# Cosine attention: the low halves of the normalised queries and keys are made on GpSimd and not on VectorE

**Profiler page.** How to read it: one execution, slowest core, us unless ns; L and a number is a source line. 1 busy time by engine, 2 the same in 40 slices (tenths; PEclk the granted TensorE clock), 3 DMA queues, 4 the chain that set the end, 5 groups by cost and what they waited for, 6 DMA issues and landing times.

```text
span 3243.6 us, 37525 instructions
## 1 busy us (share of the span) xinstructions
PE 2808.0 (87%) x12768; PEld 1637.4 (50%) x12768; DVE 2387.7 (74%) x4871; ACT 1368.5 (42%) x2551; POOL 631.5 (19%) x425
## 2 busy tenths in 40 slices
PE   3668899997899997989996989991479999999998
PEld 2545664454764444754444754440146556566564
DVE  6995788996688997687996685018876676776766
ACT  2734327744317754316772316545631221411313
POOL 2561001342001343000333000001000130400304
PEclk9988899998899999899998899995769999999999
DMA  5010000001000101000004000103020000000000
GB/s 163 1 47 1 1 1 17 24 14 50 1 1 10 27 18 50 1 1 7 24 21 67 1 1 7 27 21 108 1 30 1 1 14 1 5 9 1 14 1 14
DMA packets 57131, 65.11 MB, mean 20 GB/s; under 512 B 27414, under 2 KB 46347, under 8 KB 56305
## 3 DMA queue, kind: packets, MB, share of 16 engines
q1 hardware_dynamic: 56945, 62.75, 7.2%
HBM read 44.53 MB, written 9.19 MB: 17 GB/s over the span
## 4 chain that ended last, share of the span: by engine, by line
PE 55%; DVE 32%; ACT 5%; issue 5%; DMA 2%; POOL 1%; SPq 0%; DVEq 0%; ACTq 0%; POOLq 0%
PE psum L1881 14%; DVE arena L578 6%; PE psum L412 5%; PE psum L1081 4%; PE psum L1941 4%; PE psum L933 3%; PE psum L1195 3%; DVE arena L573 3%; PE psum L1099 3%; PE psum L913 2%; DVE arena L736 2%; PE psum L924 2%; PE psum L280 1%; DVE z_both L1608 1%; DVE arena L586 1%
## 5 line engine op out<-in xcount | busy, mean ns | idle before, releaser
L1881 PE MATMUL psum<-weights,arena 128*128 128x384 f16 x3072 | 535.1, 329 | 4.9 <-DVE arena L2237 3.9
L412 PE MATMUL psum<-arena,weights 128*128 128x512 f32 (+1 forms) x1024 | 524.8, 595 | 4.1 <-ACT arena L490 4.1
L490 ACT ACTIVATE arena<-psum,minus_scale 128x512 f32<-128x512 f32 x512 | 350.7, 686 | 217.9 <-PE psum L412 216.1
L2240 DVE SCALAR_TENSOR_TENSOR arena<-psum,arena 128x384 f32<-128x384 f32 x480 | 295.6, 616 | 194.6 <-PE psum L1881 184.6
L1881 PEld LDWEIGHTS psum<-weights,arena 128*128 128x128 f16 x3072 | 304.3, 99 | 194.1 <-issue 8.6
L633 POOL TENSOR_TENSOR arena<-arena 128x1024 f32<-128x1024 f32 x96 | 206.3, 2149 | 505.9 <-DVE arena L578 505.5
L257 POOL TENSOR_SCALAR shifted<-mean_var 128x4 f32<-128x4 f32 x40 | 9.8, 245 | 1308.8 <-DVE mean_var L234 1308.8
L2116 POOL TENSOR_TENSOR arena<-arena 128x512 f32<-128x512 f32 x112 | 147.4, 1319 | 510.0 <-ACT arena L2055 499.1
L578 DVE TENSOR_TENSOR_SCAN arena<-weights,arena 128x1026 f32<-128x1026 f32 x96 | 220.4, 2296 | 13.4 <-ACT weights L483 2.4
L412 PEld LDWEIGHTS psum<-arena,weights 128*128 128x128 f32 (+1 forms) x1024 | 166.4, 163 | 98.8 <-ACT arena L490 11.6
L402 PE MATMUL psum<-arena 128*128 128x512 f16 x512 | 195.0, 381 | 4.2 <-DMA arena<-arena 4.2
(11 more groups left out here) (346 smaller groups left out, 5201.2 us busy)
## 6 DMA issues: line engine op xcount, KB each, us to landing
arena<-arena SPq DMA_DIRECT2D x64, 128.0 KB, 2.3
arena<-head_inv SPq DMA_DIRECT2D x32, 256.0 KB, 3.4
weights<-in_qkv SPq DMA_DIRECT2D x2, 3072.0 KB, 15.4
weights<-gate_upT_kept SPq DMA_DIRECT2D x4, 1408.0 KB, 6.0
x_all<-in_x SPq DMA_DIRECT2D x4, 1024.0 KB, 12.1
weights<-in_cWkv SPq DMA_DIRECT2D x4, 1024.0 KB, 10.5
out<-x_all SPq DMA_DIRECT2D x4, 1024.0 KB, 4.4
weights<-downT_kept SPq DMA_DIRECT2D x4, 640.0 KB, 7.1
```

The costliest lines, as they stand in the source:

```text
L412: pe.matmul(psum[0:rows, 3 + turn % 2, :], value_and_ones(kt, hd), expd[:, i % 2, :], start=kt == 0, stop=kt == NT - 1).then_inc(pv2_done, 1)
L490: a.activation(expd[:, i % 2, :], psum[:, i % 3, :], ACT.Exp, bias=minus_scale[:, :], scale=SCALE / QK ** 2).then_inc(exp_done, 1)
L1881: last = pe.matmul(psum[:, n % PROJ_BANKS, 0:W3], zT_parts[:, of_z, c, k * P:(k + 1) * P], w_parts[:, c, e, of_w, :], start=c == 0 and j == 0,
L2240: step_ = v.scalar_tensor_tensor(qkv[:, k, :], src, router_w[:, k, e:e + 1], qkv[:, k, :], ALU.mult, ALU.add)
```

**Starting point.**

- median of three runs: 3245.88 us
- the profiled execution's own time: 3245.33 us
- its span: 3243.6 us
- PE busy in the span: 2808.0 us, 87%
- VectorE (DVE) busy: 2387.7 us, 74%
- ScalarE (ACT) busy: 1368.5 us, 42%
- GpSimd (POOL) busy: 631.5 us, 19%
- the first cosine stage, 472 to 514 us: PE busy: 40.99 of 42 us
- the same: DVE, ACT, POOL busy: 38.31, 33.74, 0.00 us
- the same: granted clock of PE: 1.00

**Computes.**

```python
def _L1_attn_ref(x, Wq, Wkv, Wo):
    # HEADS = 8, DIM_HEAD = 64, SCALE = 16.0, INNER = 512
    q = (x @ Wq).reshape(b, n, HEADS, DIM_HEAD).transpose(0, 2, 1, 3)
    kv = x @ Wkv
    k = kv[..., :INNER].reshape(b, n, HEADS, DIM_HEAD).transpose(0, 2, 1, 3)
    v = kv[..., INNER:].reshape(b, n, HEADS, DIM_HEAD).transpose(0, 2, 1, 3)
    q = _l2norm(q)
    k = _l2norm(k)
    logits = jnp.einsum('bhid,bhjd->bhij', q, k) * SCALE - SCALE
    p = jnp.exp(logits)
    row_sums = jnp.clip(p.sum(axis=-1, keepdims=True), EPS)
    out = jnp.einsum('bhij,bhjd->bhid', p, v) / row_sums
    out = out.transpose(0, 2, 1, 3).reshape(b, n, INNER)
    return out @ Wo
...
x = x + _L1_attn_ref(_layernorm(x, axis=-1), L1_attn_Wq, L1_attn_Wkv, L1_attn_Wo)
```

**Change tried.** The subtraction that makes the low half of a piece leaves VectorE's loop. GpSimd gets a loop of its own over the 16 pieces with the same subtraction, which waits for the scaled piece and for its high half and signals the same semaphore. It stands in GpSimd's program behind the norms of the stage and ahead of the loop over heads. GpSimd waits at the end until all 16 subtractions are through.

```diff
@@ in cosine_dve
                     v.tensor_tensor(x_unit[:, i % 4], psum[:, i % 4, :].rearrange("p (h x) -> p h x", h=CH),
                                     x_inv[:, i].unsqueeze(2).to_broadcast([P, CH, CD]), ALU.mult).then_inc(cx_scaled, 1)
-                if u >= 2:
-                    i = u - 2
-                    v.wait_ge(cx_high, i + 1)
-                    v.wait_ge(cx_scaled, i + 1)
-                    v.tensor_tensor(x_parts[:, i % 4, :, 1], x_unit[:, i % 4], x_parts[:, i % 4, :, 0],
-                                    ALU.subtract).then_inc(cx_split, 1)
                 for k in VALUES_AFTER.get(u - 1, []):
                     keep_values(k)
@@ a new function
+        def cosine_pool(g):
+            for i in range(UNITS):
+                g.wait_ge(cx_scaled, i + 1)
+                g.wait_ge(cx_high, i + 1)
+                g.tensor_tensor(x_parts[:, i % 4, :, 1], x_unit[:, i % 4], x_parts[:, i % 4, :, 0],
+                                ALU.subtract).then_inc(cx_split, 1)
+            g.wait_ge(cx_split, UNITS)
@@ in GpSimd's batch
                 norm_pool(g, n + 1)
                 norm_pool(g, n + 2)
+                cosine_pool(g)
                 loop_pool(g, True, scan)
```

**Outcome.** The edit hardly moved the run time (-0.17%).

| | before | after |
|---|---|---|
| median of 20 runs each | 3242.97 us | 3238.59 us |
| ratio, 95% interval | | 0.9983 (0.9976 to 0.9990) |
| span of the profiled execution | 3243.6 us | 3237.6 us |
| its own time | 3245.33 us | 3239.32 us |

The ratio is a gain of 5.5 us, with an interval of 3.2 to 7.8 us (0.10% and 0.24% of 3243); the medians differ by 4.4 us. The change makes the kernel a little faster; the forecast was a gain of 3.5 us and a time of 3242.4 us in a range of 3237 to 3248 us. The 20 times of either kernel lie in two groups some 5 us apart (before 3240.3 to 3241.5 and 3244.5 to 3247.2 us, after 3233.7 to 3236.3 and 3238.4 to 3241.2 us), and one execution of the changed kernel in a later set, 7384.34 us, stands outside all ratios.

A forecast was written before the change was run, and what follows sets the result against it. The matrix engine was taken to set the pace where the change acts, so only its tail stalls could come back. 3245.9 us less 3.5 us gave 3242.4 us, with a range of 3237 to 3248 us.

The forecast's parts named there:

- the matrix engine sets the pace: Cosine stages: the matrix engine turns one piece every 2.22 us mid-stage, and VectorE's subtraction is nearly always done early.
- a stall of 1.0 us a stage: Tail of each cosine stage: the matrix engine waits for piece 13's late subtraction, 4.0 us in all four stages.
- piece 13's low half would be there earlier: Stage tail: low half ready on GpSimd at about 509.95 against 510.77, giving back about 0.8 to 0.9 us a stage.
- mid-stage has room for 1.27 us: Mid-stage: a high half ending at 487.21 is turned at 490.24, 3.0 us for a 1.27 us instruction, no new stall.
- pace of 2.22 us: Middle of a cosine stage: time for the matrix engine to turn one piece, 488.02 to 490.24, projections between.
- the way to slower: GpSimd subtractions take some 2.5 us, 0.28 us over the pace; 3268 us in all, chance of slower 0.08.
- a possible drag on GpSimd: VectorE at work beside GpSimd, or the f16 operand and result, could make each GpSimd subtraction some 2.5 us.

**Why the prediction was right.**

The forecast was a gain of 3.5 us, all of it from four stalls of the matrix engine, one at the end of each of the four cosine stages; the timed runs gave 5.5 us (3.2 to 7.8). A stage turns 16 pieces of queries and keys, 0 to 15, and for each the low half is the subtraction that moved to GpSimd. Point by point:

**That the matrix engine sets the pace, and that only a stall of 1.0 us a stage can come back: right, and the main cause.** Before the change the matrix engine stood idle four times, 4.0 us in all, for the low half of piece 13 in the tail of each cosine stage. After it, its matmuls do not wait for a low half at all, and the four stages are shorter by 1.06, 1.07, 1.07 and 1.08 us, 4.28 us together. Nearly all of the 43.6 us of subtractions that left VectorE was work which nobody waited for; taking it away brought time only by making that one stall shorter.

**That piece 13's low half would be there earlier: right, with one term left out.** It was put at 0.8 to 0.9 us a stage, from a high half that ends when it did before, an instruction of 1.27 us on GpSimd and some signalling, 1.35 us together. The subtraction took 1.157 us and came 1.31 us behind the high half, signalling included, where VectorE's had come 2.17 us behind it: 0.86 us, as forecast. What the forecast put at nothing is VectorE's relief: with less to do it scaled piece 13 sooner, and the high half ended 0.81 us before the matrix engine began with piece 12, and not 0.61 us. These 0.20 us a stage are the 0.8 us between the 4.28 us of the four stages and the 3.5 us that were said. So the low half came 1.06 us earlier against the matrix engine's piece 12, and the whole stall went.

**That mid-stage has room for 1.27 us, because a high half is there 3.0 us before its piece is turned: right.** The changed kernel has no stall there. Even with each subtraction done twice on GpSimd, 2.35 us a piece, the matrix engine lost nothing from piece 3 to piece 12 of a stage. The narrow places were the two ends: 0.74 us of stall before piece 0 and 1.43 us before piece 13. The stage grew from 50.4 to 53.3 us, and the kernel was 7.5 us slower than before the change. The pace of 2.22 us holds for two steps of three; the third, with a value tile in it, takes 3.94 us (490.24 to 494.17 before the change), 2.79 us in the mean.

**That the way to slower would be a slow subtraction, some 2.5 us: did not come.** All 64 took 1.154 to 1.162 us. No row gave the 2.5 us, and the price put on it, every one of the 64 pieces late by what exceeds 2.22 us, is not how a slow subtraction costs: at 2.35 us the loss stood at the ends of a stage.

**What the prediction did not see: GpSimd can hold VectorE.** It named VectorE's work as a possible drag on GpSimd, but not the other way round, and counted GpSimd's work as free for VectorE. In the changed kernel that comes out by order: VectorE's clip, a short instruction of 0.16 us that keeps the root of a head's sum of squares above a tiny constant, begins 0.11 us before GpSimd's subtraction. Once a stage it begins inside one, and then takes 0.26 us. With all low halves on GpSimd and a useless sum of 0.68 us put back into VectorE's queue, the clip fell behind GpSimd's start in most pieces, lasted until GpSimd had finished (median 0.88 us), VectorE needed 2.96 us a piece against the matrix engine's mean of 2.79 us, the stage took 56.3 us and the kernel 23 us more than before the change. With the clip left out of that same kernel the stage was 50.40 us, as short as in the changed kernel. So the change also needs that all the subtractions leave VectorE, so that its clips run ahead of GpSimd's work: with piece 13 alone moved, the clip was held once a stage (0.90 us), piece 14 became late in place of piece 13, the stage took 51.24 us, and the kernel was no faster than before (0.9998, interval 0.9990 to 1.0007).

**Relief or place in the queue?** Did piece 13's low half come sooner because VectorE had less to do, or because it no longer stands in VectorE's queue? Both, and they overlap. With all pieces but 13 moved and the clip in place the stage was 50.85 us where it was 51.47 us: a shorter queue alone gives 0.62 us. With the clip left out, so that nothing is held, the kernel before had a stage of 50.86 us and piece 13 alone on GpSimd made it 50.43 us: the place in the queue gives the remaining 0.43 us. So does the changed kernel without the clip and with useless sums in VectorE's queue (50.40 us, 0.46 us less). Putting the subtraction earlier in VectorE's own queue gave a stage of 52.09 us: VectorE then waits 0.69 us for the high half and passes the wait on to all that follows.

The four stages make 4.3 us, which lies inside the interval of the timed gain; its middle, 5.5 us, is 1.2 us more. In the profiled executions the rest of the kernel differs by 1.7 us in sum, with parts in both directions; the largest, 2.2 us less behind the last stage, goes with a fall of the matrix engine's clock that the kernel before had there. Whether the change has a part in that is not shown.

**What to carry to other kernels.**

Read the gain of an offload from the stalls of the engine that sets the pace, not from the work moved: here 43.6 us moved gave 4.3 us, the four stalls and little else. Before moving work to GpSimd, list the VectorE instructions that can run beside it, and look whether short ones with two SBUF tensors, or from SBUF to SBUF with a constant, fall inside GpSimd's longer ones: here a clip of 0.16 us became 0.88 us, and a change that gains 4.3 us could have lost 23. A wait that stands in an ordered queue delays everything behind it (a stage of 52.09 us with VectorE waiting for the high half), so the operation with the late input did best on the engine that had nothing else to do in the stage. Where the gain is a tenth or two of a per cent, measure the stage and not the kernel.

**What the runs showed of the hardware.**

**VectorE waits for GpSimd's whole instruction, to 0.03 us.** Every clip that began inside a GpSimd subtraction ended 0.02 to 0.03 us behind it (510.85 and 510.83 us with piece 13 alone moved; 508.37 and 508.34 us with VectorE kept busy), wherever in the subtraction it began. Both forms are held alike, the maximum with a constant (median 883 ns) and the maximum of two SBUF tensors (877 ns). GpSimd is not slowed by it: 1.147 to 1.163 us in every run. The sum over 512 elements (0.67 to 0.69 us), the reciprocal (0.19 to 0.21 us) and the scaling from PSUM (0.69 us), begun inside a subtraction, were not held. The Trainium skill, SBUF — State Buffer, section Who interferes with whom, says that the one that comes second is blocked for the whole instruction and not slowed, and that a sum along the row does not take part; both agree with these rows. The case in which VectorE comes first with a long instruction of that kind was not tried.

**The clock of the matrix engine fell behind a cosine stage in some executions and not in others.** In the profiled execution of the kernel before, PE's clock was 1.00 through the fourth stage; PE then stood idle 2.28 us for the swap transfer, ran three matmuls of 0.38 us, and from the fourth on the clock was lower (0.50 from 2008 to 2012, the level of 1.2 GHz), while PE worked with gaps of up to 0.67 us; from 2012.46 its matmuls have their short durations again (the first fence is the kernel before, the second the kernel after, both from the timeline):

```profile
2004.74 0.38 PE L402 MATMUL psum<-arena 128*128 128x512 f16 x1 [2.28 <-DMA arena<-arena]
...
2007.45 1.97 PE L412 MATMUL psum<-arena,weights 128*65 128x512 f32 x2 [0.67 <-ACT arena L490]
...
2012.46 1.02 PE L412 MATMUL psum<-arena,weights 128*65 128x512 f32 x2
```

```profile
2000.92 0.38 PE L402 MATMUL psum<-arena 128*128 128x512 f16 x1 [2.28 <-DMA arena<-arena]
...
2003.63 1.07 PE L412 MATMUL psum<-arena,weights 128*65 128x512 f32 x2 [1.25 <-ACT arena L490]
...
2006.26 1.02 PE L412 MATMUL psum<-arena,weights 128*65 128x512 f32 x2
```

From the first matmul of the heads to the third pair of L412 it is 7.72 us in the one and 5.34 us in the other, 2.4 us for one fall. The idle times ahead of it are the same, 2.28 us. The kernel before has a second, shorter fall behind its third stage (0.53 from 1524.0 to 1527.6). In the profiles of other kernels of this study the fall stands behind the third or fourth stage in some (behind the fourth with VectorE busy and no clip, whose stage was 50.40 us and whose profiled time was 3242.0 us), behind all four in the two kernels with a held clip and a stage of 56 us, and behind none of them in the four profiled executions of the changed kernel and of the same kernel with the exponential's table loaded earlier (3237.7 to 3239.4 us). What decides whether it comes was not tested.
